# A four-layer sequence kernel: the second scan in paired form, its GpSimd work behind a wait, and LSTM biases written by ScalarE

## The chip, the cores and the metric

The kernel runs on one core of one Trainium2 chip. The metric is the device time of one execution in microseconds. Before the change it is 1269.81 us, the median of 3 runs (1268.19 to 1270.61).

## The reference, cut to what matters

x is (8, 512, 256): 8 sequences of 512 steps with 256 features. Four layers are applied, each with a residual.

```python
x = x + L0(x, cond)     # a Haar transform and back, gated: in effect x * gate, plus x
x = x + L1(x, cond)     # shared GLU + top 2 of 8 experts (gelu), divided by 3
# L2, an LSTM over 512 steps:
A = x_t @ Wx + b + h @ Wh
c = sigmoid(A_f) * c + sigmoid(A_i) * tanh(A_g);  h = sigmoid(A_o) * tanh(c)
x = x + hs
# L3, a second scan over the same steps, z_t = x_t:
gate = sigmoid(s @ Ws.T + z_t @ Wz.T + b2)
s = tanh(s * (1 - alpha) + gate * z_t)
x = x + ss
```

## The kernel before

Features lie on the partitions (2 tiles of 128), the 8 sequences are columns. A chunk is 16 steps (128 tokens), a part is 8 steps. All engines are programmed by hand: each has one loop over s = BEGIN..END, and all order between them is by semaphores. Every engine executes its own list in order.

In iteration s the LSTM does step s and the second scan does step s - LAG (LAG = 11). Around them the MoE of later chunks and the input projections are done in small pieces. base(c) = 16c - 23, and v = s - base(c) is the position of iteration s in the work of chunk c; PIECES gives TensorE's pieces by v: `router` at -14, the `up` and `down` products of the ten units at 0 to 17, `turn` (a transpose) at 18, and the input projections of the LSTM, `gate`, at 20 to 30 (half 0 at 20 to 22, half 1 one tile a step at 23 to 30). ORDER sorts the pieces of an iteration: gate, up, down, turn, router. With k = s mod 16 an iteration holds v = k + 7 mod 16 of one or more chunks: k = 11 holds v = 2, 18 and -14 of three chunks.

Every product is made in float16 with a high and a low half of both sides (W_hi a_hi + W_lo a_hi + W_hi a_lo). For h, `h_both` holds both halves side by side, so that one matmul with 16 columns takes both against W_hi, and a reduce over PSUM adds the two results (`gate_sums`, L714).

TensorE in iteration s (L899): waits for `hi_ready`, low weights for f (fo_ps) and i, g (ig_ps); waits for `lo_ready`, high weights for both; the scan's 12 matmuls (8 on `s_hi`, 4 on `s_lo`); the o tiles of fo_ps; then `fill(s)`, the pieces. The next iteration follows behind them.

VectorE (L717): `early`; sums of f and of i, g; `late`; `parts`; sum of o; the cell; `gated` (L741) and `s_pre` (L748) of the scan, with a routing operation in between; the high half of h (L756), h (L758), the low half of h (L762), which increments `lo_ready`. `early` holds among others z (L649), x2T (L660, behind `router_done`) and sums of the experts.

ScalarE (L444): copies to high halves, the tanh or gelu of the up products, the tanh of i, f, g (L472), of the scan's gate (L476), of o (L481), of the cell (L484), and then the scan's state twice, `s_hi` (L488) and `s_hist` (L489).

GpSimd (L380): in iteration s the low halves of x1 (L387, at v = -14), of x2 (L393), of z (L398), y (L404), the routing's power (L411), and then for the scan `s_lo` (L416) and `leaked` (L418), behind `s_hist_ready`. `router` on TensorE (L871) begins with `pe.wait_ge(x1_low, c + 1)`.

The LSTM's bias is added by a matmul of `bias_parts` with `pick_tok` at the start of each gate tile (L807); `start=(j == 0)` clears the bank. L787 is the line of the helper `add`, by which nearly all matmuls are recorded.

## Time and profile before

| | us |
|---|---|
| median of 3 runs | 1269.81 |
| the profiled execution | 1271.16 |
| its span | 1269.4 |
| TensorE busy | 1217.5 (96%) |
| VectorE busy | 1135.6 (89%) |
| ScalarE busy | 702.2 (55%) |
| GpSimd busy | 382.7 (30%) |
| share of the chain that ended last: TensorE, VectorE, ScalarE | 91%, 5%, 1% |

Busy times count an instruction from its start to its modelled end, and neighbours on one engine overlap, so 96% is not a full pipe. Starts of matmuls tell more than their durations. The chain that ended last is followed back from the last instruction. In the rows in order of time the columns are start and duration in us, engine, line, operation, output and inputs, shapes and count; in the grouped rows they are busy us, mean ns of one, and the idle time before them with what ended it.

### The profile page before, as it was taken

Reading aid. Unit: us, or ns where it says so; the run is one execution under the profiler, and the core shown is the slowest. Engines: PE = TensorE matmul, PEld = TensorE weight load, DVE = VectorE, ACT = ScalarE, POOL = GpSimd, SP = SyncE. Lnnn points to the kernel's source line nnn. Section 1 sums busy time; section 2 is a strip of 40 time slices with the busy share of each in tenths; the row PEclk is TensorE's granted clock in tenths of the full one; section 3 lists DMA queues with packets and bytes.
Section 4 is the critical chain, followed back from the end, with each engine's and each line's share of the span. In section 5 each row is a group of like instructions: output and inputs, shape, how many; then the busy total and the mean of one; then the engine's idle time right before and its main releaser. Section 6 shows DMA issues by size and latency. Waiting matters only on the chain.

```text
span 1269.4 us, 81517 instructions
## 1 busy us (share of the span) xinstructions
PE 1217.5 (96%) x33812; PEld 1165.7 (92%) x33812; DVE 1135.6 (89%) x6833; ACT 702.2 (55%) x3780; POOL 382.7 (30%) x1300
## 2 busy tenths in 40 slices
PE   4899999999999999999999999999999999999984
PEld 4689999999999999999999999999999999999873
DVE  6889999999999999999999999999999999999863
ACT  4555555555555555555555555555555555555543
POOL 3112333333223333223333323233332233332222
PEclk8999999999999999999999999999999999999855
DMA  9000000000000000000000000000000000000000
GB/s 301 7 8 11 12 9 11 12 13 12 11 12 9 11 13 12 13 11 8 13 10 13 12 11 13 9 12 10 13 13 11 13 9 12 6 9 9 6 7 8
DMA packets 34627, 22.62 MB, mean 18 GB/s; under 512 B 19280, under 2 KB 33232, under 8 KB 34256
## 3 DMA queue, kind: packets, MB, share of 16 engines
q1 hardware_dynamic: 33024, 17.31, 4.7%
q8 instruction: 265, 4.34, 1.5%
q14 instruction: 106, 0.87, 0.2%
q10 hardware_dynamic: 1232, 0.10, 0.1%
HBM read 13.20 MB, written 4.19 MB: 14 GB/s over the span
## 4 chain that ended last, share of the span: by engine, by line
PE 91%; DVE 5%; issue 2%; ACT 1%; POOL 1%; DMA 1%; ACTq 0%; POOLq 0%; DVEq 0%
PE fo_ps L787 20%; PE up_ps L787 20%; PE ig_ps L787 20%; PE tok_ps L787 17%; PE scan_ps L787 14%; DVE gate_sums L714 1%; DVE moe_sum L611 1%; DMA router_bias<-router_b_dram 1%; PE tok_ps L868 0%; DVE gated L741 0%; DVE s_pre L748 0%; DVE parts L731 0%; ACT cell_gates L472 0%; DVE h_both L756 0%; DVE hid_lo L636 0%
## 5 line engine op out<-in xcount | busy, mean ns | idle before, releaser
L416 POOL TENSOR_TENSOR s_lo<-s_hist,s_hi 128x16 f16<-128x16 f32 x511 | 128.8, 252 | 791.8 <-ACT s_hist L489 791.7
L472 ACT ACTIVATE cell_gates<-gate_sums 128x48 f32<-128x48 f32 x512 | 125.1, 244 | 307.0 <-DVE gate_sums L714 306.9
L787 PE MATMUL fo_ps<-h_both,Wh_lo 128*128 128x8 f16 x4096 | 251.6, 167 | 15.1 <-DVE h_both L756 12.7
L787 PE MATMUL fo_ps<-h_both,Wh_hi 128*128 128x16 f16 x4096 | 250.5, 169 | 0.0
L714 DVE TENSOR_REDUCE gate_sums<-fo_ps 128x16 f32<-128x32 f32 x1024 | 190.4, 186 | 56.7 <-PE fo_ps L787 49.3
L787 PEld LDWEIGHTS fo_ps<-h_both,Wh_lo 128*128 128x128 f16 x4096 | 192.1, 96 | 44.7 <-DVE h_both L756 19.5
L787 PE MATMUL up_ps<-x_hi,W1e_hi 128*128 128x128 f16 x1024 | 194.2, 220 | 2.1 <-DVE hid_hi L625 1.7
L787 PE MATMUL up_ps<-x_hi,W1e_lo 128*128 128x128 f16 x1024 | 193.9, 220 | 0.0
L787 PE MATMUL up_ps<-x_lo,W1e_hi 128*128 128x128 f16 x1024 | 193.9, 220 | 0.0
L481 ACT ACTIVATE cell_gates<-gate_sums 128x16 f32<-128x16 f32 x512 | 111.3, 217 | 148.5 <-DVE gate_sums L714 148.5
L787 PE MATMUL ig_ps<-h_both,Wh_hi 128*128 128x16 f16 x4096 | 176.5, 169 | 0.0
L787 PEld LDWEIGHTS fo_ps<-h_both,Wh_hi 128*128 128x128 f16 x4096 | 175.2, 96 | 0.0
L787 PE MATMUL ig_ps<-h_both,Wh_lo 128*128 128x8 f16 x4096 | 175.0, 166 | 0.0
L787 PE MATMUL scan_ps<-s_hi,leakW_hi 128*128 128x8 f16 x2048 | 162.7, 166 | 9.5 <-ACT s_hi L488 9.5
L787 PE MATMUL scan_ps<-s_hi,leakW_lo 128*128 128x8 f16 x2048 | 162.3, 166 | 0.0
L787 PE MATMUL tok_ps<-W2e_hi,hid_hi 128*128 128x256 f16 x512 | 139.6, 273 | 2.9 <-DVE hid_lo L636 2.0
L787 PE MATMUL tok_ps<-W2e_lo,hid_hi 128*128 128x256 f16 x512 | 139.8, 273 | 0.0
L787 PE MATMUL tok_ps<-W2e_hi,hid_lo 128*128 128x256 f16 x512 | 139.7, 273 | 0.0
L787 PEld LDWEIGHTS ig_ps<-h_both,Wh_lo 128*128 128x128 f16 x4096 | 139.1, 96 | 0.0
L787 PEld LDWEIGHTS ig_ps<-h_both,Wh_hi 128*128 128x128 f16 x4096 | 138.9, 96 | 0.0
L488 ACT ACTIVATE s_hi<-s_pre 128x16 f16<-128x16 f32 x511 | 111.0, 217 | 49.7 <-DVE s_pre L748 10.1
L787 PEld LDWEIGHTS scan_ps<-s_hi,leakW_hi 128*128 128x128 f16 x2048 | 126.5, 96 | 10.4 <-ACT s_hi L488 10.4
(164 smaller groups left out, 4613.7 us busy)
## 6 DMA issues: line engine op xcount, KB each, us to landing
x_in<-x_dram SPq DMA_DIRECT2D x32, 128.0 KB, 2.5
out_dram<-y SPq DMA_DIRECT2D x64, 64.0 KB, 1.9
W1e_sb<-W1e_dram SPq DMA_DIRECT2D x4, 512.0 KB, 9.0
W2e_sb<-W2e_dram SPq DMA_DIRECT2D x4, 512.0 KB, 8.8
w_sb<-w_dram SPq DMA_DIRECT2D x3, 512.0 KB, 8.4
Wx_sb<-Wx_dram SPq DMA_DIRECT2D x1, 1024.0 KB, 10.0
Wh_sb<-Wh_dram SPq DMA_DIRECT2D x1, 1024.0 KB, 11.1
gateW<-L_W_dram SPq DMA_DIRECT2D x2, 256.0 KB, 3.3
```

Source lines behind the costliest of these rows:

```text
L416: pool.tensor_tensor(s_lo[:, (scan + 1) % 2], was, s_hi[:, (scan + 1) % 2], ALU.subtract)\
L472: act.activation(now[:, 0:3 * HB], gate_sums[:, s % 2, 0:3 * HB], ACT.Tanh, scale=0.5 / SCALE)\
L481: act.activation(now[:, 4 * HB:5 * HB], gate_sums[:, s % 2, 3 * HB:4 * HB], ACT.Tanh, scale=0.5 / SCALE)
L488: act.activation(s_hi[:, (scan + 1) % 2], s_pre[:, :, :], ACT.Tanh).then_inc(s_hi_ready, 1)
L611: ins = dve.scalar_tensor_tensor(out=moe_sum[:, :], in0=got, scalar=combine[:, c % 2, q - SHARED:q - SHARED + 1], in1=moe_sum[:, :], op0=A ...
L714: return dve.tensor_reduce(gate_sums[:, s % 2, to].rearrange("p (j b) -> p j b", b=B), ps[:, :, tiles, at:at + B].rearrange("p a j b -> p ...
L787: return mm(to, w, a, start=start, stop=True, skip_group_check=True)
```

## The change

The second scan takes the form that the LSTM has: `s_both` holds both halves of its state, 4 matmuls of 8 columns (low weights) and 4 of 16 (high weights) take the place of 12 of 8, and VectorE adds the two results from PSUM. The tanh of the gate then goes into `s_turn`, and one `tensor_tensor_scan` makes 2 * s * (1 - alpha) + z + tanh * z from pairs (`s_turn`, `s_add`); GpSimd puts the leaked state plus z into `s_add`. z is kept once, in `s_add`; its high half is made by ScalarE.

The order changes with it. TensorE does the scan's low weights before o, one filling piece and o next, then the scan's high weights. VectorE does the paired scan between h and the low half of h. ScalarE does the scan's two state tanhs at the start of the next iteration, behind the first gelu. GpSimd's operations on x1, x2, z and y are preceded by `behind_h(s)`, a wait for the low half of h that VectorE writes at the end of iteration s.

From the second chunk on the bias matmuls of the LSTM are gone: ScalarE copies `ig_seed` or `fo_seed` (128x512: the biases in the first half, zeros in the second) into the bank at v = 15, 17, 24 and 27, and the first gate tile of the bank waits for it. The tile gate(1,0) moves from v = 23 to 24. GpSimd makes the seeds at s = base(0), from one more input that ScalarE's queue loads. The other parts of the diff rename tensors and semaphores or set up constants.

```diff
 for j in range(8):
-    PIECES[23 + j] = [("gate", 1, j)]
+    PIECES.setdefault(max(23 + j, 24), []).append(("gate", 1, j))
...
+SEED_AT = {("ig", 0): 15, ("fo", 0): 17, ("ig", 1): 24, ("fo", 1): 27}
...
+                for seed, tiles in ((ig_seed, IG_TILES), (fo_seed, FO_TILES)):
+                    pool.memset(seed[:, 1], 0.0).then_inc(seed_ready, 1)
+                    for j, tile in enumerate(tiles):
+                        factor = (2 if P * tile >= G else 1) * SCALE
+                        pool.tensor_scalar(seed[:, 0, j, :], bias_cols[:, tile:tile + 1].broadcast_to([P, PTOK]),
+                                           factor, None, ALU.mult).then_inc(seed_ready, 1)
+            def behind_h(s):
+                if 0 <= s < T - 1:
+                    pool.wait_ge(lo_ready, s + 2)
+            def add_leaked(scan):
+                add = s_add[:, scan // PART % 2, scan % PART].rearrange("p b k n -> p k b n")
+                pool.wait_ge(z_ready, scan // PART + 1)
+                pool.wait_ge(leaked_ready, scan + 1)
+                pool.tensor_tensor(add[:, :, :, 1], add[:, :, :, 0], leaked[:, :, :], ALU.add).then_inc(add_ready, 1)
...
                     if v == X1_SPLIT_AT and c > 0:
                         pool.wait_ge(x1_high, c + 1)
+                        behind_h(s)
                         pool.tensor_tensor(x1_p[1][:, c % 2], x1T[:, c % 3], x1_p[0][:, c % 2], ALU.subtract)\
                             .then_inc(x1_low, 1)
...
                             pool.wait_ge(x2_high, 2 * c + half + 1)
+                            behind_h(s)
                             pool.tensor_tensor(x2_p[1][:, :, toks], x2T[:, c % 2, :, toks], x2_p[0][:, :, toks],
                                                ALU.subtract).then_inc(x2_low, 1)
...
+                    pool.wait_ge(z_high, p + 1)
+                    behind_h(s)
+                    pool.tensor_tensor(z_p[1][:, :, :], z_of[p % 2], z_p[0][:, :, :], ALU.subtract).then_inc(z_split, 1)
...
+                    behind_h(s)
+                    pool.tensor_tensor(y[:, p % 2].rearrange("p k t b -> p k (t b)"), z_of[p % 2],
+                                       s_hist[:, p % 2].rearrange("p k t b -> p k (t b)"), ALU.add).then_inc(y_ready, 1)
...
-                    pool.tensor_tensor(s_lo[:, (scan + 1) % 2], was, s_hi[:, (scan + 1) % 2], ALU.subtract)\
+                    pool.tensor_tensor(s_both[:, (scan + 1) % 2, :, 1, :], was, s_both[:, (scan + 1) % 2, :, 0, :], ALU.subtract)\
                         .then_inc(s_lo_ready, 1)
                     pool.tensor_tensor(leaked[:, :, :], was, leak[:, :, :], ALU.mult).then_inc(leaked_ready, 1)
+                    add_leaked(scan + 1)
...
+            def gelu(s, to):
+                for c, v in live(s):
...
+            def next_state(scan):
+                if not 0 <= scan < T:
+                    return
+                act.wait_ge(s_pre_done, scan + 1)
+                if scan < T - 1:
+                    act.activation(s_both[:, (scan + 1) % 2, :, 0, :], s_pre, ACT.Tanh, scale=0.5).then_inc(s_hi_ready, 1)
+                act.activation(s_hist[:, scan // PART % 2, :, scan % PART, :], s_pre, ACT.Tanh, scale=0.5)\
+                   .then_inc(s_hist_ready, 1)
             for s in range(BEGIN, END + 1):
+                scan = s - LAG
+                gelu(s, 0)
+                next_state(scan - 1)
+                gelu(s, 1)
+                p = part_at(s, Z_AFTER)
+                if p is not None:
+                    wait(act, scan_in_done, p)
+                    act.wait_ge(z_ready, p + 1)
+                    act.activation(z_p[0][:, :, :], z_of[p % 2], ACT.Copy).then_inc(z_high, 1)
...
+                for c, v in live(s):
+                    for (which, half), at in SEED_AT.items():
...
+                        if c > 0 and v == at:
+                            act.wait_ge(seed_ready, SEEDS)
+                            if which == "ig":
+                                act.wait_ge(ig_summed, STEPS * (c - 1) + PART * (half + 1))
+                                act.activation(ig_ps[half][:, :, :, :].rearrange("p a j t -> p (a j t)"),
+                                               ig_seed[:, :, :, :].rearrange("p a j t -> p (a j t)"), ACT.Copy)\
+                                   .then_inc(ig_seeded, 1)
...
-                if 0 <= scan < T:
-                    act.wait_ge(s_done, scan + 1)
-                    act.activation(s_gate[:, :, :],
-                                   scan_ps[:, :, scan % PART * B:(scan % PART + 1) * B], ACT.Tanh,
-                                   scale=0.5 / SCALE).then_inc(s_sig, 1)
...
-                    act.wait_ge(s_pre_done, scan + 1)
-                    if scan < T - 1:
-                        act.activation(s_hi[:, (scan + 1) % 2], s_pre[:, :, :], ACT.Tanh).then_inc(s_hi_ready, 1)
-                    act.activation(s_hist[:, scan // PART % 2, :, scan % PART, :], s_pre[:, :, :], ACT.Tanh)\
-                       .then_inc(s_hist_ready, 1)
+                    act.wait_ge(s_summed, scan + 1)
+                    act.activation(s_turn[:, :, :, 1].rearrange("p b k -> p k b"),
+                                   s_sums[:, :].rearrange("p (k b) -> p k b", b=B), ACT.Tanh, scale=0.5 / SCALE).then_inc(s_sig, 1)
...
-                    for to in (z_p[0][:, :, :], z[:, p % 2].rearrange("p k t b -> p k (t b)")):
-                        ins = dve.scalar_tensor_tensor(
-                            out=to, in0=h2[:, p % 2].rearrange("p k t b -> p k (t b)"), scalar=0.5,
-                            in1=x2T[:, c % 2, :, PTOK * half:PTOK * (half + 1)], op0=ALU.mult, op1=ALU.add)
-                    ins.then_inc(z_ready, 1)
+                    dve.scalar_tensor_tensor(
+                        out=z_of[p % 2], in0=h2[:, p % 2].rearrange("p k t b -> p k (t b)"), scalar=0.5,
+                        in1=x2T[:, c % 2, :, PTOK * half:PTOK * (half + 1)], op0=ALU.mult, op1=ALU.add)\
+                        .then_inc(z_ready, 1)
...
-                    dve.wait_ge(s_sig, scan + 1)
-                    dve.scalar_tensor_tensor(out=gated[:, :, :], in0=s_gate[:, :, :], scalar=1.0,
-                                             in1=z[:, scan // PART % 2, :, scan % PART, :], op0=ALU.add,
-                                             op1=ALU.mult).then_inc(s_gated, 1)
+                    s_at = scan % PART * B
+                    dve.wait_ge(s_done, scan + 1)
+                    dve.tensor_reduce(s_sums[:, :].rearrange("p (o b) -> p o b", b=B),
+                                      scan_ps[:, :, :, s_at:s_at + B].rearrange("p a o b -> p o b a"), AX.X, ALU.add)\
+                       .then_inc(s_summed, 1)
                 route_step(s)
-                if 0 <= scan < T:
-                    dve.wait_ge(s_gated, scan + 1)
-                    dve.wait_ge(leaked_ready, scan + 1)
-                    dve.scalar_tensor_tensor(out=s_pre[:, :, :], in0=gated[:, :, :], scalar=0.5,
-                                             in1=leaked[:, :, :], op0=ALU.mult, op1=ALU.add).then_inc(s_pre_done, 1)
...
-                    if s < T - 1:
-                        dve.wait_ge(h2_ready, s + 1)
-                        dve.tensor_tensor(h_both[:, (s + 1) % 2, :, 1, :], h_now, h_both[:, (s + 1) % 2, :, 0, :],
-                                          ALU.subtract).then_inc(lo_ready, 1)
+                if 0 <= scan < T:
+                    dve.wait_ge(s_sig, scan + 1)
+                    dve.wait_ge(add_ready, scan + 1)
+                    dve.tensor_tensor_scan(out=s_links[:, :, :, :].rearrange("p b k n -> p (b k n)"),
+                                           data0=s_turn[:, :, :, :].rearrange("p b k n -> p (b k n)"),
+                                           data1=s_add[:, scan // PART % 2, scan % PART].rearrange("p b k n -> p (b k n)"),
+                                           initial=0.0, op0=ALU.mult, op1=ALU.add).then_inc(s_pre_done, 1)
+                if 0 <= s < T - 1:
+                    dve.wait_ge(h2_ready, s + 1)
+                    dve.tensor_tensor(h_both[:, (s + 1) % 2, :, 1, :], h_now, h_both[:, (s + 1) % 2, :, 0, :],
+                                      ALU.subtract).then_inc(lo_ready, 1)
...
-                add(to, bias_parts[:, :], pick_tok[:, tile], start=(j == 0))
+                if c == 0:
+                    add(to, bias_parts[:, :], pick_tok[:, tile], start=(j == 0))
+                elif j == 0:
+                    if which == "ig":
+                        pe.wait_ge(ig_seeded, 2 * (c - 1) + half + 1)
+                    else:
+                        pe.wait_ge(fo_seeded, 2 * (c - 1) + half + 1)
...
                     pe.wait_ge(s_hi_ready, scan + 1)
                     for o in range(KD):
                         for k in range(KD):
-                            for w in leak_p:
-                                add(scan_ps[:, o, s_at:s_at + B], w[:, k, P * o:P * (o + 1)], s_hi[:, scan % 2, k, :])
-                    pe.wait_ge(s_lo_ready, scan + 1)
-                    for o in range(KD):
-                        for k in range(KD):
-                            ins = add(scan_ps[:, o, s_at:s_at + B], leak_p[0][:, k, P * o:P * (o + 1)],
-                                      s_lo[:, scan % 2, k, :])
-                    ins.then_inc(s_done, 1)
+                            add(scan_ps[:, 0, o, s_at:s_at + B], leak_p[1][:, k, P * o:P * (o + 1)],
+                                s_both[:, scan % 2, k, 0, :])
+                pieces = fill_pieces(s)
                 if 0 <= s < T:
+                    fill(pieces[:1])
+                    pieces = pieces[1:]
                     pe.wait_ge(f_summed, s + 1)
                     for j in range(2, 4):
                         low_weights(fo_ps, j, FO_TILES[j])
                     for j in range(2, 4):
                         ins = high_weights(fo_ps, j, FO_TILES[j])
                     ins.then_inc(o_done, 1)
-                fill(s)
+                if 0 <= scan < T:
+                    pe.wait_ge(s_lo_ready, scan + 1)
+                    for o in range(KD):
+                        for k in range(KD):
+                            ins = add(scan_ps[:, :, o, s_at:s_at + B], leak_p[0][:, k, P * o:P * (o + 1)],
+                                      s_both[:, scan % 2, k])
+                    ins.then_inc(s_done, 1)
+                fill(pieces)
+                p = part_at(s, SCAN_INPUTS_AFTER)
+                if p is not None:
+                    scan_inputs(p)
```

## Rows read from the trace of the kernel before

**Rows 1.** VectorE in order of time: first and last of 511 writes of h's high half.

```profile
59.24 0.17 DVE L756 SCALAR_TENSOR_TENSOR h_both<-cell_gates,tanh_c 128x16 f16<-128x16 f32 x1 [0.20 <-ACT tanh_c L484]
...
1245.90 0.17 DVE L756 SCALAR_TENSOR_TENSOR h_both<-cell_gates,tanh_c 128x16 f16<-128x16 f32 x1
```

**Rows 2.** All engines in order of time, iteration 251 (k = 11).

```profile
640.78 0.18 DVE L756 SCALAR_TENSOR_TENSOR h_both<-cell_gates,tanh_c 128x16 f16<-128x16 f32 x1
...
641.02 0.25 PE L787 MATMUL fo_ps<-h_both,Wh_lo 128*128 128x8 f16 x4
...
641.33 0.24 PE L787 MATMUL fo_ps<-h_both,Wh_hi 128*128 128x16 f16 x4
...
641.59 0.67 POOL L387 TENSOR_TENSOR x_lo<-x1T,x_hi 128x256 f16<-128x256 f32 x1
...
641.63 0.17 PE L787 MATMUL scan_ps<-s_hi,leakW_hi 128*128 128x8 f16 x1
...
641.81 0.17 PE L787 MATMUL scan_ps<-s_hi,leakW_lo 128*128 128x8 f16 x1
641.81 0.23 DVE L714 TENSOR_REDUCE gate_sums<-ig_ps 128x32 f32<-128x64 f32 x1
...
642.07 0.24 ACT L472 ACTIVATE cell_gates<-gate_sums 128x48 f32<-128x48 f32 x1 [0.61 <-DVE gate_sums L714]
642.13 0.22 PE L787 MATMUL up_ps<-x_hi,w_hi 128*128 128x128 f16 x1
642.19 0.22 PE L787 MATMUL up_ps<-x_hi,w_lo 128*128 128x128 f16 x1
...
642.46 0.18 DVE L714 TENSOR_REDUCE gate_sums<-fo_ps 128x16 f32<-128x32 f32 x1
...
643.02 0.17 PE L787 MATMUL tok_ps<-router_hi,x_hi 128*128 128x8 f16 x1
643.03 0.17 DVE L756 SCALAR_TENSOR_TENSOR h_both<-cell_gates,tanh_c 128x16 f16<-128x16 f32 x1
...
643.26 0.26 PE L787 MATMUL fo_ps<-h_both,Wh_lo 128*128 128x8 f16 x4
643.33 0.17 DVE L762 TENSOR_TENSOR h_both<-h,h_both 128x16 f16<-128x16 f32 x1
```

**Rows 3.** TensorE in order of time, iteration 242: a bias matmul.

```profile
621.31 0.19 PE L787 MATMUL ig_ps<-pick_tok,bias_parts 128*128 128x64 bf16 x1
621.34 0.19 PE L787 MATMUL ig_ps<-x_hi,Wx_hi 128*128 128x64 f16 x1
```

**Rows 4.** Groups of instructions by line: GpSimd's s_lo, parts, gate_tanh.

```profile
L416 POOL TENSOR_TENSOR s_lo<-s_hist,s_hi 128x16 f16<-128x16 f32 x511 | 128.8, 252 | 791.8 <-ACT s_hist L489 791.7
...
L731 DVE SCALAR_TENSOR_TENSOR parts<-cell_gates 128x32 f32<-128x32 f32 x512 | 98.7, 193 | 16.5 <-ACT cell_gates L472 16.5
...
L454 ACT ACTIVATE gate_tanh<-up_ps 128x256 f32<-128x256 f32 x64 | 24.0, 374 | 12.5 <-PE up_ps L787 12.5
```

**Rows 5.** VectorE and GpSimd in order of time: hid_lo alone, and beside s_lo.

```profile
621.13 0.42 DVE L636 TENSOR_TENSOR hid_lo<-hid,hid_hi 128x256 f16<-128x256 f32 x1
...
645.68 0.42 DVE L636 TENSOR_TENSOR hid_lo<-hid,hid_hi 128x256 f16<-128x256 f32 x1
...
645.81 0.36 POOL L416 TENSOR_TENSOR s_lo<-s_hist,s_hi 128x16 f16<-128x16 f32 x1 [1.18 <-ACT s_hist L489]
```

**Rows 6.** ScalarE in order of time: two copies of 128x512.

```profile
16.22 0.61 ACT L434 ACTIVATE W1e_hi<-W1e_sb 128x512 f16<-128x512 f32 x1
16.74 0.62 ACT L434 ACTIVATE w_hi<-w_sb 128x512 f16<-128x512 f32 x1
```

**Rows 7.** TensorE in order of time, the second chunk's router.

```profile
24.34 0.19 PE L787 MATMUL tok_ps<-router_hi,x_hi 128*128 128x8 f16 x1 [4.38 <-POOL x_lo L387]
```

**Rows 8.** Stretches, all engines and PE alone: us, busy times, granted clock, DMA.

```profile
58.00:95.00 37.00, 34.79 (x888) 32.02 (x889) 32.84 (x191) 17.80 (x85) 5.54 (x14) 1.00 0.03 7
...
1196.00:1199.00 3.00, 2.10 (x49) 0.74 0.03 5
```

More of the change, by code:

```diff
@@ L111, in build @@
 def build(nc, x, cond, vec_cols, L0_W1, L0_W2, router_W, router_b, w1, w3, w2, W1e, W2e,
-          Wx, Wh, bias_rows, L3_W, out):
+          Wx, Wh, bias_rows, lstm_bias_cols, L3_W, out):
     with ExitStack() as ctx:
@@ L208, in build @@
         h2 = sb("h2", [P, 2, KD, PART, B])
-        z = sb("z", [P, 2, KD, PART, B])
-        s_gate = sb("s_gate", [P, KD, B])
-        gated = sb("gated", [P, KD, B])
+        s_add = sb("s_add", [P, 2, PART, B, KD, 2])
+        s_turn = sb("s_turn", [P, B, KD, 2])
+        s_links = sb("s_links", [P, B, KD, 2])
+        z_of = [s_add[:, r, :, :, :, 0].rearrange("p t b k -> p k (t b)") for r in range(2)]
+        s_pre = s_links[:, :, :, 1].rearrange("p b k -> p k b")
         leaked = sb("leaked", [P, KD, B])
-        s_pre = sb("s_pre", [P, KD, B])
-        s_hi = sb("s_hi", [P, 2, KD, B], F16)
-        s_lo = sb("s_lo", [P, 2, KD, B], F16)
+        s_both = sb("s_both", [P, 2, KD, 2, B], F16)
+        s_sums = sb("s_sums", [P, KD * B])
         s_hist = sb("s_hist", [P, 2, KD, PART, B])
@@ L354, in _ @@
                 .then_inc(lo_ready, 1)
-            pool.tensor_tensor(s_lo[:, 0], condT[:, :, :], s_hi[:, 0], ALU.subtract).then_inc(s_lo_ready, 1)
+            pool.tensor_tensor(s_both[:, 0, :, 1, :], condT[:, :, :], s_both[:, 0, :, 0, :], ALU.subtract).then_inc(s_lo_ready, 1)
             pool.tensor_tensor(leaked[:, :, :], condT[:, :, :], leak[:, :, :], ALU.mult).then_inc(leaked_ready, 1)
@@ L412, in _ @@
                             .then_inc(exp_ready, 1)
+                if scan == -1:
+                    add_leaked(0)
                 if 0 <= scan < T - 1:
@@ L880, in router, with fill_pieces, fill @@
                 ins.then_inc(router_done, 1)
-            def fill(s):
+            def fill_pieces(s):
                 pieces = [(ORDER[piece[0]], c, piece) for c, v in live(s) for piece in PIECES.get(v, [])]
-                for _, c, piece in sorted(pieces, key=lambda one: one[0]):
+                return sorted(pieces, key=lambda one: one[0])
+            def fill(pieces):
+                for _, c, piece in pieces:
                     if piece[0] == "gate":
```

64 lines of the change are left out of this document (34 added, 30 removed).

## The prediction, made before the change was run

> **What bounds the kernel now.** I read the page first, then the instructions of single steps in order of time. TensorE is busy for 96% of the span and holds 91% of the chain that ended last, by the table above, so it looks like the one bound. The steps say more. I call the time from one write of h's high half (L756) to the next a step. The 511 writes run from 59.24 to 1245.90, so a mean step is 1186.66 / 510 = 2.33 us [rows 1]. Sorted by k = s mod 16 (the place in a chunk, 31 chunks), the median steps are, for k = 0 to 15: 2.50, 2.30, 2.30, 2.38, 2.30, 2.30, 2.30, 2.30, 2.29, 2.25, 2.44, 2.25, 2.26, 2.24, 2.38, 2.38, together 36.97 us. The long ones are those with the most matmuls. The short ones stop at 2.24 to 2.26 whatever TensorE has to do: k = 11 shows why [rows 2]. TensorE's fo_ps low halves at 641.02, high halves at 641.33 and ig_ps behind them, the sum on VectorE at 641.81, tanh on ScalarE at 642.07, parts, the o sum at 642.46, cell, tanh_c, and the next h at 643.03. That is the LSTM's own loop, and its floor is 2.25 us. So each step takes the larger of TensorE's work and the loop, and what TensorE saves beyond the floor brings nothing.
>
> Below, +t is time after the h write that opens a step (640.78 in rows 2).
>
> **Part 1, fewer matmuls.** The scan's matmuls go from 12 a step to 8. Eight of them with 8 columns start from 641.63 to 641.81, 0.025 each [rows 2], so four are 0.10. The LSTM's bias matmuls (64 columns, 0.03 each by two starts [rows 3]) go from chunk 1 on: one for each gate tile, so three at k = 13 and 14, two at 15, one at 1 to 7. The gate tile of k = 0 (7 matmuls, 0.20) moves to k = 1 (6 left, 0.17). TensorE's work becomes 2.20 at k = 0, 2.34 at k = 1, 2.17 to 2.25 at 2 to 7, 2.19 at 8, 2.34 at 10, 2.20 and 2.22 at 14 and 15: nearly all under the loop. Gain down to 2.25: 0.25 (k = 0), 0.05 (2), 0.13 (3), 0.05 each (5, 6, 7), 0.13 each (14, 15), together 0.84 a chunk, times 31.5 = 26.5 us. k = 1, 4, 8 and 10 are counted with their stalls.
>
> **Part 2, does the loop keep its floor?** TensorE's o tiles now stand behind four scan matmuls and one filling piece: +0.85, +0.95, and with an up piece (6 x 0.056) o from +1.28 to +1.48. Its last matmul ends at +1.63; the o sum stands at +1.68 today, so 0.03 is left. VectorE sums the scan in the slot of the old gated operation (+1.89, 0.18 like the o sum [rows 2]); ScalarE's tanh of it goes behind tanh_c at +2.14. VectorE is ready for the paired scan at +0.19 of the next step, 0.1 later than that tanh ends. The scan then pushes h's low half, which today starts at +0.30 only because it waits for h; TensorE needs it at +0.55. tensor_tensor_scan is in no row. Nearest is the 128x32 operation on two SBUF inputs, 0.193 [rows 4]; the far end is two such passes, 0.39; below nothing is excluded, as it is an extra instruction between h and its low half. I take 0.2, the near row: VectorE starts the next instruction some 0.08 before one ends, so the low half starts at +0.31 instead of +0.30, ends at +0.48, and the floor stays up to 0.24. At 0.39 the floor rises by 0.16. The Trainium skill's page "DVE: opcode table, instruction layouts, handler registers and perf-mode slots", section 6 (Datapath and trigger behaviour), says that this scan runs at half throughput; the two sums in rows 2, of 32 and of 64 elements, take 0.18 and 0.23, so by it an estimate is 0.193 + 0.05 = 0.24, and the sum would be the same. ScalarE's s_hi moves from +0.05 to +0.44 and ends at +0.67, before +0.85. GpSimd's s_lo ends at about +1.02, before +1.48; its new addition (511 x 0.25, like s_lo [rows 4]) ends by +1.6 and is wanted at +2.44.
>
> **Part 3, GpSimd held behind lo_ready.** It issues the low half of x1 (L387) at position -14, k = 11. Today that runs at 641.59, takes 0.67 and is there when TensorE's router piece of the same step asks at 643.02 [rows 2]. With the hold it waits for the low half of h that this same step's end writes: 643.33 + 0.17 + 0.04 = 643.54 to 643.57, its end 644.24, router 644.28. TensorE executes in order, and the next step's fo_ps low halves stand behind the router: 0.15 of matmuls later they start at 644.43 rather than 643.26, the low halves take 0.31, and the high halves start near 644.71 rather than 643.58. That is +1.13 us, and nobody else can fill it. VectorE's x2T also waits for router_done and pushes the f sum by some 0.05. Chunks 3 to 31 do this with s >= 0: 29 x 1.18 = 34.2 us. The bounds are 0.9 and 1.4 a time. The other held operations are wanted a step or more later, or at once with slack: x2's low half ends at about +1.02 where the gate tile asks at +0.95, in a step (k = 13) that has 0.17 to spare. What the hold could bring is seen in [rows 5]: beside GpSimd's s_lo VectorE's hid_lo takes 0.42, as without it; it is s_lo that grows, to 0.36 against a mean of 0.25 [rows 4]. So I price the gain at nothing. The Trainium skill's GPSIMD Engine Reference, section 8 (Key points), says that GpSimd's SBUF interfaces are shared and contend with VectorE's instructions that have two SBUF inputs; by it an estimate of the relief is what s_lo grows by, 0.11, for seven wide operations a chunk, 24 us, and the sum would give 1285 (within rival D). The rows give VectorE 0.00.
>
> **Part 4, the biases as 128x512 writes of ScalarE,** four a chunk from chunk 1 on. No row has ScalarE writing 512 into PSUM; copies of 128x512 into SBUF take 0.61 and follow each other by 0.52 [rows 6]. ScalarE comes to the seed at +0.68, behind s_hi and s_hist. (a) k = 1 and k = 4: PIECES puts gate(1,0) and gate(1,4) in the very step of their seeds (24, 27), and they are the first piece, before o. TensorE asks at +0.95, the seed is out at +1.29 and seen at +1.34: 0.39 idle. k = 1 becomes 2.34 + 0.39 = 2.73 (+0.43), k = 4 2.17 + 0.39 = 2.56 (+0.26). (b) k = 8: the copy of z's high half is now ScalarE's and waits for VectorE's z until +0.79, then 0.2 to the next start, the seed at +1.00, and the gates' tanh follows at +1.53, due at +1.29: 2.49 against 2.29, +0.20. (c) k = 10: gate_tanh (0.374 [rows 4]) and seed put that tanh at +1.49: 2.45 against 2.44, +0.01. Sum 0.90 x 31 = 27.9 us, with bounds of 12 (PSUM writes at half the price) and 40. The other ScalarE steps fit: two gelus and the z copy of k = 0 end their slots at +1.16.
>
> **Part 5, ends.** Ten seed operations stand on GpSimd before the x1 low half for which TensorE already waits 4.38 us [rows 7]: 10 x 0.27 = 2.7 (as s_lo's 0.25; their bounds are 1 and 5), less some 0.7 by which VectorE is behind there, +2 us. The extra DMA issue falls where ScalarE idles until 10.48. In the last 11 scan-only steps (1.61 each) the sum and the paired scan replace two operations: about +0.1 each, +1 us.
>
> **The sum:** -26.5 + 34.2 + 27.9 + 3 = +38.6. Profiled execution: 1271.16 + 38.6 = 1309.8, its span some 2 less. It stands 1.35 above the median of 1269.81, so 1308.4 for the median; I say 1309.
>
> **Rivals.** (A) Faster: x1's low half is there in time, and the seeds too, so only the gain of part 1 shows with 3 us of ends: 1269.8 - 26.5 + 3 + some 2 = 1248. For it: TensorE was the bound nearly everywhere. It decides at the router: TensorE would have to reach it 1.2 us later than it does, and part 1 makes it earlier. 0.07, and 0.02 that partial hiding lands within 0.2% of before (about what a measurement of this kernel can tell from no change). (B) The paired scan costs 0.39: 0.16 on 11 loop-bound steps of 16, 352 x 0.16 = +56, 1365; half of it 1337. 0.10. (C) The stall at k = 11 lowers TensorE's clock. In [rows 8] it stays at 1.00 (2.4 GHz) at 94% busy in chunk 0, and falls to 1.2 GHz only when the last chunk's up matmuls are gone, after a gap of 0.99. Then the 18 up matmuls of k = 12 cost twice 0.056 each, +1.0, 29 times: 1338. 0.06. (D) The seeds are cheap or hidden, or the hold relieves VectorE after all, and the router's stall stays: 1309 - 28 = 1281. 0.07. (E) As forecast, 0.68, in 1292 to 1326.
>
> **Numbers.** Forecast 1309. Range 1283 to 1342, which takes in E, nearly all of C, the lower half of B and some of D. Slower 0.91 (B to E), same 0.02, faster 0.07.
>
> **What would show it.** Right: one step in 16 (k = 11) at 3.3 to 3.5 us, with TensorE's router matmuls waiting 1.1 to 1.3 us for GpSimd's x_lo, 29 times; k = 1 and 4 with TensorE waiting some 0.4 for ScalarE's write to ig_ps or fo_ps; most other steps at 2.24 to 2.28; the paired scan at 0.24 or less; the clock at 1.00. Wrong: loop-bound steps above 2.30 (the scan, or o), router matmuls without a wait, or ScalarE's 128x512 writes far from 0.6.

## The result: 1373.4 us, slower by 8.2%

| | us | against before |
|---|---|---|
| before, median of 4 runs | 1269.0 (1268.0 to 1270.6) | |
| after, median of 4 runs | 1373.4 (1370.2 to 1375.9) | 1.082, 95% interval 1.0804 to 1.0836 |
| forecast | 1309 (1283 to 1342) | |

The sign was right, the size was not: +104 us instead of +39. The page of after: the span, the busy times, TensorE's granted clock in 40 slices, and the chain that ended last.

```profile
span 1374.1 us, 78186 instructions
...
PE 1237.7 (90%) x31268; PEld 1135.2 (83%) x31268; DVE 1109.3 (81%) x6769; ACT 820.2 (60%) x3968; POOL 522.5 (38%) x1823
...
PEclk8999999999999999999999999999999999999955
...
PE 46%; DVE 29%; ACT 15%; issue 7%; POOL 3%; DMA 0%; ACTq 0%; POOLq 0%; DVEq 0%
```

TensorE held 91% of the chain and now holds 46%. Its mean granted clock is 0.925 (before 0.968; the slices, in tenths, hide it). The time was then split by steps, as the prediction did: first and last write of h's high half [rows 1].

```profile
63.92 0.18 DVE L814 SCALAR_TENSOR_TENSOR h_both<-cell_gates,tanh_c 128x16 f16<-128x16 f32 x1 [0.20 <-ACT tanh_c L550]
...
1348.76 0.18 DVE L814 SCALAR_TENSOR_TENSOR h_both<-cell_gates,tanh_c 128x16 f16<-128x16 f32 x1 [0.18 <-ACT tanh_c L550]
```

So 4.7 us more before the first h, 98.2 in the 510 steps, 1.8 behind the last. The median step by k = s mod 16 (s = 33 to 479, h write to h write; a wait of iteration k's last piece, the router, shows in the step of k + 1; "best" is the last experiment but one):

| k | 0 | 1 | 2 | 3 | 4 | 5 | 6 | 7 | 8 | 9 | 10 | 11 | 12 | 13 | 14 | 15 | sum |
|---|---|---|---|---|---|---|---|---|---|---|---|---|---|---|---|---|---|
| before | 2.50 | 2.30 | 2.30 | 2.38 | 2.30 | 2.30 | 2.30 | 2.30 | 2.29 | 2.25 | 2.44 | 2.25 | 2.26 | 2.24 | 2.38 | 2.38 | 37.17 |
| after | 2.47 | 2.55 | 2.50 | 2.37 | 2.47 | 2.33 | 2.25 | 2.25 | 2.69 | 2.25 | 2.41 | 2.38 | 3.50 | 2.47 | 2.95 | 2.25 | 40.10 |
| best | 2.45 | 2.31 | 2.25 | 2.37 | 2.25 | 2.24 | 2.25 | 2.25 | 2.25 | 2.25 | 2.34 | 2.37 | 2.25 | 2.33 | 2.41 | 2.28 | 36.85 |

Steps with nothing in the way are at the loop's floor of 2.25. The step of k = 12 in after, in order of time (rows 2 answer to it):

```profile
695.26 0.17 DVE L814 SCALAR_TENSOR_TENSOR h_both<-cell_gates,tanh_c 128x16 f16<-128x16 f32 x1
...
695.57 0.16 DVE L827 TENSOR_TENSOR h_both<-h,h_both 128x16 f16<-128x16 f32 x1
...
695.88 0.67 POOL L418 TENSOR_TENSOR x_lo<-x1T,x_hi 128x256 f16<-128x256 f32 x1 [1.36 <-DVE h_both L827]
...
696.60 0.18 PE L852 MATMUL tok_ps<-router_hi,x_hi 128*128 128x8 f16 x1 [1.28 <-POOL x_lo L418]
...
696.76 0.24 PE L852 MATMUL fo_ps<-h_both,Wh_lo 128*128 128x8 f16 x4
...
698.78 0.31 PE L852 MATMUL up_ps<-x_hi,W1e_hi 128*128 128x128 f16 x1
...
698.84 0.18 DVE L814 SCALAR_TENSOR_TENSOR h_both<-cell_gates,tanh_c 128x16 f16<-128x16 f32 x1
```

This is the stall of part 3, event by event: x1's low half waits for h's, the router waits 1.28 for it, and fo_ps behind the router is at +1.50 instead of +0.24. But the up matmul at 698.78 takes 0.31, where it took 0.22. The same stretch in windows (us, busy of PE, PEld, DVE, ACT, POOL, granted clock, DMA share, GB/s):

```profile
695.47:696.47 1.00, 0.00 (x0) 0.00 (x0) 0.26 (x3) 0.35 (x2) 0.59 (x1) 1.00 0.00 0
696.47:697.47 1.00, 0.87 (x35) 0.88 (x36) 0.46 (x3) 0.07 (x1) 0.66 (x4) 1.00 0.00 0
697.47:698.47 1.00, 1.00 (x28) 1.00 (x25) 1.00 (x8) 0.58 (x3) 0.00 (x0) 0.64 0.00 0
698.47:699.47 1.00, 1.00 (x12) 1.00 (x11) 1.00 (x9) 0.64 (x5) 0.01 (x1) 0.50 0.00 0
```

TensorE did nothing for 1.28 us, and some 1 us after it resumed it was granted half its clock (1.2 of 2.4 GHz), until 701. That came behind 25 of the 29 stalls and not always for as long: behind four stalls k = 13, 14 and 15 are at 2.30, 2.35 and 2.25, while in nine chunks k = 15 too takes 3.06 to 3.26. The medians of the table hide both. The two other long places are the biases' writes (k = 1) and z's path (k = 8):

```profile
629.88 0.58 ACT L532 ACTIVATE ig_ps<-ig_seed 128x512 f32<-128x512 f32 x1
...
630.61 0.19 PE L852 MATMUL ig_ps<-x_hi,Wx_hi 128*128 128x64 f16 x1 [0.33 <-ACT ig_ps L532]
...
685.93 0.39 DVE L711 SCALAR_TENSOR_TENSOR s_add<-h,x2T 128x128 f32<-128x128 f32 x1
...
686.42 0.43 ACT L510 ACTIVATE z_hi<-s_add 128x128 f16<-128x128 f32 x1
...
687.28 0.23 ACT L543 ACTIVATE cell_gates<-gate_sums 128x48 f32<-128x48 f32 x1
...
L821 DVE TENSOR_TENSOR_SCAN s_links<-s_turn,s_add 128x32 f32<-128x32 f32 x512 | 111.4, 218 | 5.0 <-ACT s_turn L553 3.3 <-issue 1.7
```

TensorE waits 0.33 for the write. At k = 8 the gates' tanh is at +1.75 (h write at 685.53) instead of +1.33. The last line settles the unknown of part 2: the paired scan takes 0.218.

### The profile page after: what moved, and what is told of

It reads as the page before. It is cut to its first block, busy times and chain, and to the rows that moved or that the text cites. A ratio compares the mean times of both kernels' runs of the same rounds, so it can differ in the third digit from the quotient of the medians.

```text
span 1374.1 us, 78186 instructions
## 1 busy us (share of the span) xinstructions
PE 1237.7 (90%) x31268; PEld 1135.2 (83%) x31268; DVE 1109.3 (81%) x6769; ACT 820.2 (60%) x3968; POOL 522.5 (38%) x1823
## 4 chain that ended last, share of the span: by engine, by line
PE 46%; DVE 29%; ACT 15%; issue 7%; POOL 3%; DMA 0%; ACTq 0%; POOLq 0%; DVEq 0%
PE ig_ps L852 11%; PE fo_ps L852 11%; PE up_ps L852 10%; PE tok_ps L852 8%; DVE gate_sums L776 8%; PE scan_ps L852 6%; ACT cell_gates L547 4%; DVE parts L793 4%; DVE hid_lo L700 3%; DVE h L816 3%; ACT ig_ps L532 2%; ACT fo_ps L537 2%; DVE moe_sum L675 2%; ACT tanh_c L550 2%; DVE s_links L821 2%
## 5 line engine op out<-in xcount | busy, mean ns | idle before, releaser
L852 PE MATMUL fo_ps<-h_both,Wh_lo 128*128 128x8 f16 x4096 | 256.9, 168 | 27.6 <-DVE h_both L814 24.8
L852 PEld LDWEIGHTS fo_ps<-h_both,Wh_lo 128*128 128x128 f16 x4096 | 201.7, 99 | 80.1 <-DVE h_both L814 68.0
L449 POOL TENSOR_TENSOR s_both<-s_hist,s_both 128x16 f16<-128x16 f32 x511 | 111.0, 217 | 392.5 <-ACT s_hist L497 392.2
L852 PE MATMUL up_ps<-x_hi,W1e_hi 128*128 128x128 f16 x1024 | 203.7, 227 | 3.5 <-DVE hid_hi L689 3.0
L852 PE MATMUL up_ps<-x_lo,W1e_hi 128*128 128x128 f16 x1024 | 204.8, 228 | 0.0
L852 PE MATMUL up_ps<-x_hi,W1e_lo 128*128 128x128 f16 x1024 | 204.6, 228 | 0.0
L496 ACT ACTIVATE s_both<-s_links 128x16 f16<-128x16 f32 x511 | 117.5, 230 | 101.8 <-DVE s_links L821 94.6
L408 POOL TENSOR_TENSOR s_add<-s_add,leaked 128x16 f32<-128x16 f32 x512 | 129.9, 254 | 74.1 <-POOL leaked L451 1.3
L700 DVE TENSOR_TENSOR hid_lo<-hid,hid_hi 128x256 f16<-128x256 f32 x320 | 136.2, 426 | 0.0
L451 POOL TENSOR_TENSOR leaked<-s_hist,leak 128x16 f32<-128x16 f32 x511 | 134.3, 263 | 0.0
```

The source lines that it names most:

```text
L408: pool.tensor_tensor(add[:, :, :, 1], add[:, :, :, 0], leaked[:, :, :], ALU.add).then_inc(add_ready, 1)
L449: pool.tensor_tensor(s_both[:, (scan + 1) % 2, :, 1, :], was, s_both[:, (scan + 1) % 2, :, 0, :], ALU.subtract)\
L451: pool.tensor_tensor(leaked[:, :, :], was, leak[:, :, :], ALU.mult).then_inc(leaked_ready, 1)
L496: act.activation(s_both[:, (scan + 1) % 2, :, 0, :], s_pre, ACT.Tanh, scale=0.5).then_inc(s_hi_ready, 1)
L700: dve.tensor_tensor(hid_p[1][:, r], hid[:, r], hid_p[0][:, r], ALU.subtract).then_inc(hid_ready, 1)
L852: return mm(to, w, a, start=start, stop=True, skip_group_check=True)
```

## The experiments

The hold is the wait `behind_h`; an operation is called stretched when it takes longer than its usual time. Theory when they began: the stall costs 36 us and the clock behind it 27; the writes and z's path cost what the step table shows; the hold's gain was open. All are edits of the kernel after, unless said.

**1. No hold.**

```diff
             def behind_h(s):
-                if 0 <= s < T - 1:
-                    pool.wait_ge(lo_ready, s + 2)
+                return
```

> The changed kernel (1373.4 us) without the wait for h's low half before GpSimd's operations on x1, x2, z and y; all else stays. Theory: the hold costs twice, by TensorE's wait for x1's low half before the router (29 times 1.28 us in the trace) and by the granted clock that falls to 0.50 behind it (k = 13, 14 and 15 together 0.67 us longer than before instead of 0.26 shorter, so 0.9 us, times 29). Together some 34 + 27 = 61 us: 1312, no router wait, clock 1.00 to the last chunk. Rival, that the clock falls for another reason (fewer small matmuls, 0.39 us waits for the seeds): 1339 at best, clock still 0.50 at k = 13. Rival, that the hold relieves VectorE: VectorE's operations get longer and less than 61 comes back.

1344.5 us (ratio 1.0608, 1.0591 to 1.0626): 29 gained, not 61. The stall is gone and the slow clock nearly so (outside the head and the last chunks 6.8 us at half clock, 116 in after), but k = 11 now takes 2.79, k = 6 2.45, k = 12 to 14 0.07 to 0.12 more than before. VectorE's `parts` (L792 there) is over its median of 0.19 in 42 steps, by 15 us in all, the cell's next op (L798) in 139, by 23 us; in the kernel before neither is once. So the hold does gain something.

**2. The hold taken from x1 alone.**

```diff
                         pool.wait_ge(x1_high, c + 1)
-                        behind_h(s)
```

> The changed kernel with the hold taken away from x1's low half alone; x2, z and y are still held. Theory: all of the hold's cost is the router's wait, so this gives the same as without any hold, within 3 us (1312). Rival, that the other held operations cost too (x2's low half is wanted by the first input projection of the next iteration, z's and y's sit ahead of the scan's low half): 5 to 15 us more than without any hold. Rival, that they gain: less than without any hold.

1325.6 us (1.0455, 1.0434 to 1.0476). Only k = 11 is left long, 2.80 us:

```profile
670.71 0.67 POOL L417 TENSOR_TENSOR x_lo<-x1T,x_hi 128x256 f16<-128x256 f32 x1
...
670.81 0.62 DVE L792 SCALAR_TENSOR_TENSOR parts<-cell_gates 128x32 f32<-128x32 f32 x1
```

`parts` has two inputs in SBUF and 32 columns; it starts 0.10 behind GpSimd's x_lo and ends with it, 0.62 instead of 0.19. In [rows 5] it was VectorE that had started first, and GpSimd's op that grew. And in [rows 2] x_lo ran at +0.81, clear of `parts` at +1.57; here it runs at +1.59, since the state's tanhs now come at the start of a step and GpSimd's small ops behind them. The pair makes the collision; the hold removes it.

**3. Matmuls in the stall.** 40 matmuls of 64 columns into unused columns of tok_ps, ahead of the router's wait, whose result nobody reads.

```diff
             def router(c):
+                for _ in range(40 if c >= 3 else 0):
+                    add(tok_ps[:, P:P + PTOK], bias_parts[:, :], pick_tok[:, 0])
                 pe.wait_ge(x1_low, c + 1)
```

> The changed kernel with 40 added matmuls of 64 columns (0.03 us each, 1.2 us) before the router's wait in chunks 3 to 31. They write to a part of the bank that nobody reads before it is cleared, so only TensorE's idle time is filled; the wait itself stays. Theory: the clock falls because of that idle time, so with it filled it stays at 1.00, and k = 13 to 15 come back to 2.24 to 2.30: some 27 us less, 1346, although TensorE does 1160 matmuls more. Rival, that the clock falls for something else, or that k = 13 to 15 are long for another reason (GpSimd behind its list): 1373 or more, k = 13 to 15 unchanged.

1346.2 us (1.0617). k = 12 is still 3.50, k = 13 and 14 are 2.30 and 2.35 instead of 2.47 and 2.95:

```profile
682.23 1.33 PE L852 MATMUL tok_ps<-pick_tok,bias_parts 128*128 128x64 bf16 x40
683.67 0.18 PE L852 MATMUL tok_ps<-router_hi,x_hi 128*128 128x8 f16 x1
...
685.50 0.22 PE L852 MATMUL up_ps<-x_hi,W1e_hi 128*128 128x128 f16 x1
...
685.40:686.40 1.00, 0.94 (x24) 0.77 (x22) 1.00 (x10) 0.58 (x5) 0.00 (x0) 1.00 0.00 0
```

The clock is at 1.00 in all of this run but the head and the last chunks. So the idle time is what lowers it, and that costs 27 us of the 104 (31 between the two profiled executions, at k = 13, 14 and 15).

**4. z's high half by VectorE again,** a second `scalar_tensor_tensor` into `z_p[0]`, ScalarE's copy out.

> The changed kernel with z's high half written by VectorE again, as before the change, in place of ScalarE's copy; hold and seeds stay. Theory: the copy (0.43 us of ScalarE, behind a z that is itself 0.39 long with its strided output) makes the gates' tanh late at k = 0 (by 0.2) and at k = 8 (by 0.44, with the seed behind it). Without it k = 0 comes to 2.30 and k = 8 to 2.40: 32 x (0.17 + 0.29) = 15 us less, 1358. Rival, that VectorE's second z operation takes as much out of the loop: 1370 or more.

1371.1 us (1.0814, 1.0764 to 1.0864), where 1358 was expected; its two executions, 1366.0 and 1376.3, are too far apart to say that 2 us were gained. k = 8 fell, 2.69 to 2.25, 13.9 us over the run, but k = 12 to 14 took 7 us more and the mean clock went from 0.925 to 0.918: with the clock's fall behind it, the steps do not add. k = 0 stayed at 2.48 where 2.30 was expected, so z's copy is not what makes it long.

**5. x1's low half in two instructions of 128 columns,** without its hold, as in 2.

```diff
-                        pool.tensor_tensor(x1_p[1][:, c % 2], x1T[:, c % 3], x1_p[0][:, c % 2], ALU.subtract)\
-                            .then_inc(x1_low, 1)
+                        for k in range(KD):
+                            ins = pool.tensor_tensor(x1_p[1][:, c % 2, k], x1T[:, c % 3, k], ...)
+                        ins.then_inc(x1_low, 1)
```

> As the run with x1's low half not held (1325.6 us), but that half is computed by two GpSimd instructions of 128 columns each instead of one of 256. The theory: in the iteration of k=11 VectorE's op that makes the fp16 halves of h took 0.62 us instead of 0.19 because a wide GpSimd op that reads the same memory had started 0.1 us ahead of it, and VectorE stands until that instruction has ended. With two shorter ones it stands for the first of them only: the op takes about 0.35 us, the iteration falls from 2.80 to about 2.5, and the time by 29 x 0.3 = 8 us to about 1317. The rival (VectorE waits there for something else of that iteration, a semaphore or its queue): the op still takes 0.6 us and the time stays at 1325.

1322.1 us (1.0422), 3.5 less than 2:

```profile
669.60 0.81 POOL L418 TENSOR_TENSOR x_lo<-x1T,x_hi 128x128 f16<-128x128 f32 x2
669.70 0.37 DVE L794 SCALAR_TENSOR_TENSOR parts<-cell_gates 128x32 f32<-128x32 f32 x1
...
670.11 0.33 DVE L800 SCALAR_TENSOR_TENSOR cell_gates<-parts 128x16 f32<-128x16 f32 x1
```

`parts` is 0.37, as the theory of the shared access said and the rival (a semaphore) did not. The gain is half, for the second half then holds the cell's op (0.33 instead of 0.17) in the same way.

**6. x1 one iteration earlier, all holds kept.**

```diff
-X1_AT, X1_SPLIT_AT, LOGITS_AT, POW_AT, ROUTING_AT = -15, -14, -13, -10, -9
+X1_AT, X1_SPLIT_AT, LOGITS_AT, POW_AT, ROUTING_AT = -16, -15, -13, -10, -9
```

> The changed kernel with every hold kept, but x1's sum and x1's low half issued one iteration earlier (at 16 and 15 iterations ahead of their chunk instead of 15 and 14), while the router's matmuls stay where they are. So GpSimd starts the low half as late in its iteration as before, but an iteration ahead of its reader. The theory (the stall at k=12 is the hold on x1's low half, its price is 1.25 us a chunk, and the clock's fall afterwards another 0.9): k=12 back at 2.25, k=13 to 15 at 2.30, 2.35 and 2.30, the granted clock near 1.00 outside the head and tail, and 1373.4 - 29 x (1.25 + 0.85) = about 1312 us. A rival, in which the hold costs wherever GpSimd's ops lie (the next holder is late and takes the same time elsewhere): above 1340.

1330.5 us (1.0489, 1.0459 to 1.052), 18 above what was expected. k = 12 to 15 are as expected (2.25, 2.30, 2.35, 2.25). New are k = 9 at 2.61 and k = 10 at 2.72. At k = 9 the moved sum x1T stands behind moe_sum and puts VectorE's gate sums at +1.32 instead of +0.83. k = 10 is explained by 14.

**7. As 6, and each group of gate tiles one iteration behind its write** (`{0: 25, 4: 28}.get(j, max(23 + j, 25))` for v).

> As the run with x1 one iteration earlier (expected at 1312), and the gate matmuls of the next chunk are moved so that the first of each group comes one iteration after the ScalarE writes that put its biases into the bank. The theory: TensorE's waits of about 0.3 us for those two writes go (k=1 from 2.55 to 2.35, k=4 from 2.47 to 2.35, with 0.1 more at k=5 or 2), about 0.4 us x 29 = 12 us: about 1300. The rival, in which what the writes cost is ScalarE's own time in the iteration (0.59 us ahead of the gates' tanh) and not TensorE's wait: 1312, no difference.

1314.7 us (1.0364), 15.8 less: what the writes cost at k = 1 and 4 is TensorE's wait for them. k = 1, 2, 4, 5 are at 2.25; k = 3, with three tiles, at 2.60.

**8. As 7, and z's high half by VectorE.**

> As the run before it in this list (x1 earlier, gate matmuls later; expected at 1300), and z's high half is written by VectorE as in the kernel before, not copied by ScalarE. The theory: k=8 falls by 0.44 us as it did when this was done alone, k=0 by 0.2, and with no stall at k=12 the clock does not take it back: 0.5 x 29 = 14 us, about 1286. The rival (VectorE's second strided op costs as much as the copy, here where the clock is full): 1300.

1300.0 us (1.0249), 14.7 less for the edit that gave 2.3 in 4. At full clock it is worth its 0.44 a chunk.

**9. The pair alone:** no hold, every chunk's biases by matmul, z by VectorE, gate tiles as before.

> The paired scan alone: no hold, every chunk's LSTM biases by matmul as before, gate matmuls at their old places, and z's high half by VectorE. From the run without the hold (1344.5 us): the writes of the biases cost 0.25, 0.2, 0.17 and 0.03 us at k=1, 2, 4 and 5 and the pair should bring 0.05 on each, together 0.85 a chunk; z's copy 0.44 at k=8; the head's 3.7 us of GpSimd. The theory (the collisions of GpSimd's wide ops with VectorE come with the paired order, not with the seeds, and stay): 1344.5 - 29 x 1.29 - 4 = about 1303 us, so slower than before even alone. A rival (the pair brings what its shorter chain promises, and seeds, copy and hold cost all the rest): about 1250.

1307.3 us (1.0299, 1.0278 to 1.032). The shorter scan makes the kernel slower by itself. `parts` is stretched in 66 steps (23.1 us in all), the cell's op in 136 (22.7 us). The clock also falls eight times outside the head and the last chunks, 27 us at half clock, where before has no fall; its part in the 38 us was not separated.

**10. All three parts, placed anew:** x1's sum at -17, its halves at -15, gate tiles late and spread, z by VectorE.

> All three parts of the change kept, re-placed: x1's sum two iterations earlier (17 ahead), its halves one earlier (15), each group of gate matmuls one iteration after its biases' write and spread one or two to an iteration, z's high half by VectorE. From the run with x1 one iteration earlier, later gates and z on VectorE (1300.0 us): there x1's sum shared its iteration with another wide VectorE op and cost 0.36 at k=9 and 0.28 at k=10, and three gate tiles in one iteration cost 0.2 at k=3. Theory: 1300 - 29 x 0.64 - 29 x 0.2 = about 1276 us, still not under the kernel before. Rival (x1's sum costs 0.3 wherever it stands, because VectorE has no free slot): above 1285.

1293.8 us (1.0196, 1.0179 to 1.0213), the rival's side. k = 10 stayed at 2.72, and x1T, now beside z's two ops, makes k = 8 2.58.

**11. As 10, but biases by matmul and gate tiles as before:** pair and hold only.

> As the run above it, but every chunk's LSTM biases by matmul as before and the gate matmuls at their old places: paired scan and hold only, with x1 placed so that the hold stalls nobody. Theory (TensorE has room for the bias matmuls, so writing the biases by ScalarE gives nothing and costs the head 3.7 us of GpSimd): 1276 - 5 = about 1270 us, the same as the kernel before within 0.5%. Rival (the bias matmuls are in the way of the recurrent ones and the writes save that): above 1280.

1278.1 us (1.0067, 1.005 to 1.0084). The writes of the biases, with the places of the gate tiles that go with them, cost 15.8 us even in 10, where TensorE does not wait for them: k = 10 goes from 2.72 to 2.34 (11 us), and 2.4 us of the head return.

**12. The kernel before, with the hold alone** (x1 at -17 and -15 as in 10).

> The kernel before with the hold alone: GpSimd's wide operations wait until h's low half is written, and x1's sum and halves stand two and one iterations earlier, so that no reader waits for a held half. The prediction's price for the hold's gain (nothing, since GpSimd was the one that waited): 1269 us, within 0.3% of the kernel before. Rival (the hold spares VectorE here what it spared it in the paired kernel, 19 us between the run without it and the one with x1 alone free): about 1250.

1329.3 us (1.0476, 1.0449 to 1.0502): neither. In the kernel before the hold costs 60 us, some 9 of them (0.29 a chunk at k = 8) by the moved sum:

```profile
672.58 0.67 POOL L392 TENSOR_TENSOR x_lo<-x1T,x_hi 128x256 f16<-128x256 f32 x1 [2.38 <-DVE h_both L770]
...
673.21 0.22 POOL L424 TENSOR_TENSOR s_lo<-s_hist,s_hi 128x16 f16<-128x16 f32 x1
...
673.49 0.26 PE L795 MATMUL scan_ps<-s_lo,leakW_hi 128*128 128x8 f16 x4 [0.33 <-POOL s_lo L424]
...
673.78 0.18 ACT L484 ACTIVATE s_gate<-scan_ps 128x16 f32<-128x16 f32 x1 [0.28 <-PE scan_ps L795]
```

GpSimd's list is in order, so s_lo stands behind the held op. It starts at +1.24 of its step (at +0.45 in before), the old scan's tanh stands ahead of o's on ScalarE, and h comes 0.34 later. In the paired order that tanh is behind tanh_c. s_lo is late like this (+0.80 to +1.24) in eight steps of 16, k = 0, 1, 7, 9, 11, 13, 14 and 15, which hold 40 of the 58 us between the profiled executions. Part of these is the clock: outside the head and the last chunks it falls eight times, at k = 12, 37.5 us at half clock, though TensorE never waits longer than 0.4 us there.

**13. As 11, but x1's sum back at -15 and its halves in the same iteration** (`X1_AT, X1_SPLIT_AT` = -15, -15). "Best" in the table.

> Paired scan and hold, biases by matmul, z's high half by VectorE, as in the run at 1278.1 us, but x1's sum back at its old place (15 ahead) and its halves issued in the same iteration instead of one later: ScalarE's half follows the sum at once, GpSimd's runs behind h one iteration ahead of the router. Theory (the pair does bring 0.05 us on each of seven iterations and 0.13 at k=15; in the run before that was eaten by x1's sum standing beside z's two ops at k=8, 0.29 us): 1278 - 29 x 0.3 = about 1269 us, no difference from the kernel before, because 0.13 at k=11 (the scan's inputs wait for the sum of the same iteration) and about 3 us at each end remain. Rival (the pair's chain brings nothing even with no collision): 1278 again.

1268.8 us beside 1268.8 of before (ratio 1.000, 0.9991 to 1.0009). GpSimd's op and the router in it:

```profile
638.80 0.67 POOL L418 TENSOR_TENSOR x_lo<-x1T,x_hi 128x256 f16<-128x256 f32 x1 [1.33 <-DVE h_both L824]
...
640.46 0.17 PE L849 MATMUL tok_ps<-router_hi,x_hi 128*128 128x8 f16 x1
```

No stretched op of the cell is left (three `parts`, 0.2 us in all), no fall of the clock outside the head and the last chunks, and no wait of the router. The steps sum to 36.85 against 37.17, 0.3 a chunk less. Between the profiled executions that is 7 us from first to last h, and the ends take 3 back; between the medians nothing is left.

**14. The kernel after with that one constant changed** (X1_SPLIT_AT from -14 to -15).

> The changed kernel with one constant changed: x1's halves are issued in the iteration of its sum (15 ahead) and not one later. Theory (the stall at k=12 and the clock's fall behind it are all that goes, 1.25 + 0.85 us a chunk; at k=10 ScalarE has a tanh of 256 columns, x1's high half and a bias write ahead of the gates' tanh, which puts up to 0.4 back): 1373.4 - 29 x 2.1 = 1312 us, up to 1324 with the last. Rival (the hold costs elsewhere): above 1335.

1320.0 us (1.0405, 1.0385 to 1.0426): 53 of the 104 us hang on one number. k = 10 has the 0.3 that was foreseen:

```profile
666.16 0.40 ACT L514 ACTIVATE x_hi<-x1T 128x256 f16<-128x256 f32 x1
666.46 0.59 ACT L537 ACTIVATE fo_ps<-fo_seed 128x512 f32<-128x512 f32 x1
...
666.98 0.23 ACT L543 ACTIVATE cell_gates<-gate_sums 128x48 f32<-128x48 f32 x1
```

The gates' tanh stands behind x_hi and the bias write, at +1.78 (h write at 665.20). That is also k = 10 in 6, 7, 8 and 10.

No run beats the kernel before.

## Why the prediction was wrong

Terms over the run. What is shown is the difference of the profiled executions, after less before, by steps; for k = 13 to 15 run 3 stands between them, since it has everything but the clock's fall.

| step of the prediction | forecast | shown | where |
|---|---|---|---|
| part 1 and 2, gain | -26.5 | about -9 | k = 0, 2, 3, 5, 6, 7, 9, 13, 14, 15 |
| scan's inputs wait for the sum of their own iteration | 0 | +3 | k = 11 |
| part 3, stall | +34 | +37 | k = 12 |
| the clock behind it (rival C) | 0 | +31 (27 by medians) | k = 13 to 15, after less run 3 |
| part 4, writes | +22 | +13 | k = 1, 4, 10 |
| their delays run on | 0 | +11 | k = 2, 5 |
| part 4, z's path | +6 | +13 | k = 8 |
| part 5, ends | +3 | +6.5 | first and last h |

They add up to 105, as the profiled executions do (1375.9 less 1271.16). For k = 2 and 5 the gain is taken to be the 0.05 a chunk that k = 6 and 7 show, an estimate.

**The failed step is the clock behind the stall, a term that the sum has at nothing.** It stood beside the sum as rival C, with nearly the right size (+29 for 27) and a chance of 0.06. The size is in part luck: C had the matmuls of k = 12 cost twice, but k = 12 is 3.50 with and without the fall, and k = 13 to 15 pay. [Rows 8] were read as saying that the clock holds at 94% busy. Cut finer, the same stretch and the gap in it read:

```profile
1196.90 0.26 PE L787 MATMUL fo_ps<-h_both,Wh_lo 128*128 128x8 f16 x4 [0.98 <-DVE h_both L756]
...
1197.00:1198.00 1.00, 1.00 (x42) 1.00 (x42) 0.56 (x3) 0.07 (x2) 0.40 (x2) 0.72 0.00 0
1198.00:1199.00 1.00, 1.00 (x13) 0.75 (x11) 0.72 (x6) 0.63 (x5) 0.00 (x0) 0.50 0.00 0
```

Half clock followed within about 1 us of a gap shorter than the forecast stall of 1.13. There the work thins out too, so before alone could not tell the two causes apart; it gave no ground for 0.06. 1309 + 27 is 1336, still inside the range. What then takes it out is, above all, the gain of parts 1 and 2, 17 us short, and then z's path (7), the ends (3.5), the stall, the wait of k = 11 (3 each) and the writes (2), all on one side.

**Part 1 and 2, the mis-sized gain.** The floor and the paired scan (0.218 for 0.2) held. Three things ate the gain.

- Saved matmuls were booked to their own step. The pieces of an iteration stand at its end and hold up the next one: in the step of k = 0 fo_ps's low halves start at +0.43 (before +0.49) behind the pieces of k = 15. Taking the gate tile out of k = 0 could not shorten that step: 0.03 came of the 0.25.
- The scan's next inputs waited for `s_sig` and now wait for `s_summed`, at both of their places. They start 0.15 after the end of that sum, which is idle time of 0.23 before k = 11 and 0.12 before k = 3, where 0.01 came of the 0.13:

```profile
692.52 0.18 DVE L804 TENSOR_REDUCE s_sums<-scan_ps 128x16 f32<-128x32 f32 x1
692.85 0.19 PE L852 MATMUL scan_ps<-pick_tok,bias_parts 128*128 128x64 bf16 x1 [0.23 <-DVE s_sums L804]
```

- The held low half of x2 has the fault of x1's in small. In run 3, where the clock is full (h write at 685.83):

```profile
686.44 0.48 POOL L425 TENSOR_TENSOR x_lo<-x2T,x_hi 128x128 f16<-128x128 f32 x1 [2.11 <-DVE h_both L827]
...
686.98 0.20 PE L852 MATMUL ig_ps<-x_hi,Wx_hi 128*128 128x64 f16 x1
```

It ends at +1.09, not +1.02, and the gate tile starts at +1.15; without any hold (run 9) it starts at +0.95. The "0.17 to spare" was no slack: k = 13 is 2.30 for 2.24, and its pieces run into k = 14, which stays at 2.35.

The prediction's 16 median steps add up to 37.17, not to 36.97; nothing hangs on that sum.

**Part 4 (b) and the writes.** z was there at +0.79 as forecast, but its copy started at +0.89 (686.42) and took 0.43, so the bias write behind it started at +1.23, not +1.00, and the gates' tanh at +1.75, not +1.53. Once a delay is past the slack, all of it is paid. The writes themselves were sized right (0.58 by [rows 6]), and TensorE's wait at k = 1 was 0.33 for 0.39, but the delays run on into k = 2 and 5, where the prediction had no term. What k = 1, 4 and 10 took less than forecast (9 us) stands in k = 2 and 5 (11 us).

**Part 5.** The eight scalings on GpSimd take 0.36 to 0.47 each and the two memsets 0.31, 3.7 us in all, where 0.27 each was taken:

```profile
21.67 0.31 POOL L393 MEMSET ig_seed<- 128x256 f32 x1
22.06 1.78 POOL L396 TENSOR_SCALAR ig_seed<-bias_cols 128x64 f32<-128x64 f32 x4
...
24.05 1.35 POOL L396 TENSOR_SCALAR fo_seed<-bias_cols 128x64 f32<-128x64 f32 x4
25.36 0.66 POOL L418 TENSOR_TENSOR x_lo<-x1T,x_hi 128x256 f16<-128x256 f32 x1
```

**Part 3, the hold's gain at nothing.** Against before that price holds: there no `parts` is stretched, so the hold had nothing to relieve, and in run 12 it only cost. But its reason was a wrong reading. [Rows 5] show one order of start only. With GpSimd first VectorE is the one held, the paired order brings that about, and so in the paired kernel the hold is worth much: 19 us by one edit for x2, z and y (1 against 2), and 38 us with x1's halves held too and moved one iteration ahead of the router (9 against 13, the eight falls of the clock in 9 among them). The rule that the prediction cited beside it, in the Trainium skill's GPSIMD Engine Reference, section 8 (Key points), says that GpSimd's accesses contend with VectorE's instructions of two SBUF inputs; runs 2 and 5 agree with it (0.62 and 0.37 for 0.19). The 24 us less that the prediction worked out by it did not come: before has no stretched `parts` or cell op, and with the hold it is 60 us slower (run 12).

Not tried: a version in which the scan's inputs don't wait for `s_summed`. So what that wait costs is read from the trace alone.
